# Two graph layers: row sums of the adjacency by adding DMA transfers

## The edit

From row 1 of layer 0 on, the row sums no longer come from the chunks in `raw`. GpSimd's queue reads each row's eight chunks of the adjacency from HBM a second time, even chunks into one accumulator and odd chunks into the other: the first of each overwrites, the three that follow add to what is there, each once the one before it in its accumulator has landed. VectorE waits for both, joins them by one add, and folds as before; GpSimd's next stream waits for that fold. Row 0 is summed as before. SyncE's loads from row 1 on (after the first four chunks) wait for `adj_lo` in place of the degree adds.

```diff
--- before.py
+++ after.py
@@ -73,7 +73,7 @@
         raw = sb("raw", [P, RAW, JB * WIDE])
         adj_hi = sb("adj_hi", [P, SPLIT, JB * WIDE], F32R)
         adj_lo = sb("adj_lo", [P, SPLIT, JB * WIDE], F32R)
-        deg_acc = sb("deg_acc", [P, JB * WIDE])
+        deg_acc = sb("deg_acc", [P, 2, JB * WIDE])
         deg_part = sb("deg_part", [P, WIDE])
         gath_hi = sb("gath_hi", [P, FH * WIDE], F32R)
         gath_lo = sb("gath_lo", [P, FH * WIDE], F32R)
@@ -120,7 +120,9 @@
         w_lo_ready = sem("w_lo_ready")
 
         constants_ready = sem("constants_ready")
-        deg_added = sem("deg_added")
+        deg_first_added = sem("deg_first_added")
+        deg_streamed = [sem(f"deg_streamed{s}") for s in range(2)]
+        deg_joined = sem("deg_joined")
         deg_folded = sem("deg_folded")
         deg_part_ready = sem("deg_part_ready")
         deg_quad_ready = sem("deg_quad_ready")
@@ -180,13 +182,10 @@
                 def load_row_layer0(g):
                     for k in range(CH):
 
-                        before = k - RAW
-                        if before >= 1:
-                            sp.wait_ge(deg_added, (CH - 1) * g + before)
-                        elif before == 0:
-                            sp.wait_ge(deg_added, (CH - 1) * g + 1)
+                        if same(g, 1) and k < RAW:
+                            sp.wait_ge(deg_first_added, k + RAW)
                         else:
-                            sp.wait_ge(deg_added, (CH - 1) * (g - 1) + before + CH)
+                            sp.wait_ge(lo_ready, CH * g + k - RAW + 1)
                         load_chunk(g, g, k)
                         if k == RAW - 1:
                             return_degrees(g - 1)
@@ -211,19 +210,17 @@
                 for k in range(EARLY, CH):
                     sp.dma_start(rows[:, k * JB:(k + 1) * JB, :], x_v[k]).then_inc(x_loaded[k - EARLY], 16)
                     if k >= RAW:
-                        sp.wait_ge(deg_added, max(k - RAW, 1))
+                        sp.wait_ge(deg_first_added, max(k - RAW, 1))
                     load_chunk(0, 0, k)
                     if k == 5:
                         sp.dma_start(w_raw, w_t.rearrange("l p h o -> p l (h o)")).then_inc(w_loaded, 16)
                         sp.dma_start(bias[:, :, :], biases.partition_broadcast(P)).then_inc(bias_loaded, 16)
-                with sp.Fori(1, ROWS) as g:
+                load_row_layer0(1)
+                with sp.Fori(2, ROWS) as g:
                     load_row_layer0(g)
 
                 for k in range(CH):
-                    if k < RAW:
-                        sp.wait_ge(deg_added, (CH - 1) * (ROWS - 1) + k - RAW + CH)
-                    else:
-                        sp.wait_ge(lo_ready, CH * ROWS + k - RAW + 1)
+                    sp.wait_ge(lo_ready, CH * ROWS + k - RAW + 1)
                     load_chunk(ROWS, 0, k)
                     if k == RAW - 1:
                         return_degrees(ROWS - 1)
@@ -363,28 +360,33 @@
                                             adj_hi[:, k % SPLIT, :].bitcast(F32),
                                             ALU.subtract).then_inc(lo_ready, 1)
 
-                def add_degrees(g, k):
+                def add_degrees(k):
 
                     if k == 1:
-                        if not same(g, 0):
-                            dve.wait_ge(deg_part_ready, g)
-                        nc.vector.tensor_tensor(deg_acc[:, :], raw[:, 0, :], raw[:, 1, :],
-                                                ALU.add).then_inc(deg_added, 1)
+                        nc.vector.tensor_tensor(deg_acc[:, 0, :], raw[:, 0, :], raw[:, 1, :],
+                                                ALU.add).then_inc(deg_first_added, 1)
                     elif k > 1:
-                        dve.wait_ge(deg_added, (CH - 1) * g + k - 1)
-                        nc.vector.tensor_tensor(deg_acc[:, :], deg_acc[:, :], raw[:, k % RAW, :],
-                                                ALU.add).then_inc(deg_added, 1)
+                        dve.wait_ge(deg_first_added, k - 1)
+                        nc.vector.tensor_tensor(deg_acc[:, 0, :], deg_acc[:, 0, :], raw[:, k % RAW, :],
+                                                ALU.add).then_inc(deg_first_added, 1)
 
                 def fold_degrees(g):
 
-                    dve.wait_ge(deg_added, (CH - 1) * (g + 1))
-                    nc.vector.tensor_tensor(deg_acc[:, 0:2 * WIDE], deg_acc[:, 0:2 * WIDE],
-                                            deg_acc[:, 2 * WIDE:4 * WIDE], ALU.add).then_inc(deg_folded, 1)
+                    if same(g, 0):
+                        dve.wait_ge(deg_first_added, CH - 1)
+                    else:
+                        for s in range(2):
+                            dve.wait_ge(deg_streamed[s], 16 * (CH // 2) * g)
+                        nc.vector.tensor_tensor(deg_acc[:, 0, :], deg_acc[:, 0, :], deg_acc[:, 1, :],
+                                                ALU.add).then_inc(deg_joined, 1)
+                        dve.wait_ge(deg_joined, g)
+                    nc.vector.tensor_tensor(deg_acc[:, 0, 0:2 * WIDE], deg_acc[:, 0, 0:2 * WIDE],
+                                            deg_acc[:, 0, 2 * WIDE:4 * WIDE], ALU.add).then_inc(deg_folded, 1)
                     dve.wait_ge(deg_folded, g + 1)
                     if not same(g, 0):
                         dve.wait_ge(deg_quad_ready, g)
-                    nc.vector.tensor_tensor(deg_part[:, :], deg_acc[:, 0:WIDE],
-                                            deg_acc[:, WIDE:2 * WIDE], ALU.add).then_inc(deg_part_ready, 1)
+                    nc.vector.tensor_tensor(deg_part[:, :], deg_acc[:, 0, 0:WIDE],
+                                            deg_acc[:, 0, WIDE:2 * WIDE], ALU.add).then_inc(deg_part_ready, 1)
 
                 def turn_degrees(g):
 
@@ -468,16 +470,14 @@
                         split_chunk(g, k)
                         if k == 0:
                             if degrees and not behind:
-                                add_degrees(g - 1, CH - 1)
                                 fold_degrees(g - 1)
                                 turn_degrees(g - 1)
                             split_gathered(g - 1)
+                            if same(g, 1):
+                                add_degrees(CH - 1)
                             if degrees and behind:
-                                add_degrees(g - 1, CH - 1)
                                 fold_degrees(g - 1)
                                 turn_degrees(g - 1)
-                        if k > 0 and degrees and not features:
-                            add_degrees(g, k - 1)
                         if k == 2 and degrees:
                             sum_degrees(g - 1)
                         if k == 2:
@@ -524,12 +524,12 @@
                                             feat_hi[:, blocks, :].bitcast(F32),
                                             ALU.subtract).then_inc(feat_lo_ready, 1)
 
-                add_degrees(0, 1)
+                add_degrees(1)
                 split_x(EARLY)
                 for k in range(EARLY, CH):
                     split_chunk(0, k)
                     if k > EARLY:
-                        add_degrees(0, k - 1)
+                        add_degrees(k - 1)
                     if k < CH - 1:
                         split_x(k + 1)
                 split_w(0)
@@ -578,6 +578,23 @@
                         nc.vector.scalar_tensor_tensor(shift[:, b - 2:b - 1], mean_var[:, b - 2, 0:1], -1.0,
                                                        rstd[:, b - 2:b - 1], ALU.mult,
                                                        ALU.mult).then_inc(shift_ready, 1)
+
+            @block.gpsimd
+            def _(pool):
+                def stream_degrees(g):
+                    for k in range(CH):
+                        slot = deg_acc[:, k % 2, :].rearrange("p (j i) -> p j i", j=JB)
+                        if k < 2:
+
+                            pool.wait_ge(deg_part_ready, g)
+                            pool.dma_start(slot, adj_t[g, k]).then_inc(deg_streamed[k % 2], 16)
+                        else:
+
+                            pool.wait_ge(deg_streamed[k % 2], 16 * (CH // 2 * (g - 1) + k // 2))
+                            pool.dma_start(slot, adj_t[g, k], accum_op=ALU.add).then_inc(deg_streamed[k % 2], 16)
+
+                with pool.Fori(1, ROWS) as g:
+                    stream_degrees(g)
 
             @block.tensor
             def _(pe):
```

## The program it belongs to

```python
# x: 4096 x 256, adj: 4096 x 4096, all f32
def layer0(x, adj, W, b):
    return adj @ (x @ W.T + b)

def layer1(x, adj, W, b):
    deg = adj.sum(axis=1)
    dis = (deg + 1e-8) ** (-0.5)
    h = (dis[:, None] * adj * dis[None, :]) @ x
    return h @ W.T + b

x = layernorm(x + layer0(x, adj, W0, b0))
x = layernorm(x + layer1(x, adj, W1, b1))
```

## Where the time went without the edit

| | before |
|---|---|
| time, median of 3 (lowest to highest) | 761.76 us (761.71 to 761.79) |
| profiled execution: its time / its span | 761.48 us / 759.7 us |
| busy: TensorE matmul | 746.0 us (98%) |
| busy: VectorE | 557.7 us (73%) |
| busy: ScalarE | 324.3 us (43%) |
| busy: GpSimd | 0.2 us |
| chain that ended last | TensorE 96%, DMA 1%, ScalarE 1% |
| HBM read / written | 139.26 MB / 4.26 MB, 189 GB/s over the span |
| the DMA queue of SyncE, share of 16 engines | 52.4% |

### Its profile

The page is one execution under the profiler, slowest core; times in us unless marked ns, Lnnn a source line. Parts: engine busy times, 40 slices in busy tenths (PEclk is TensorE's granted clock), DMA queues, the critical chain, the costliest instruction groups (busy, mean ns, idle before and its releaser), DMA issues.

```text
span 759.7 us, 9344 instructions
## 1 busy us (share of the span) xinstructions
PE 746.0 (98%) x3456; PEld 624.5 (82%) x3456; DVE 557.7 (73%) x591; ACT 324.3 (43%) x292; POOL 0.2 (0%) x4
## 2 busy tenths in 40 slices
PE   6999999999999999999999999999999999999996
PEld 5788888888888888888888888888888888888885
DVE  6899999888998989999799554735646455554644
ACT  5643634424353343533576344353442434334342
POOL 0000000000000000000000000000000000000000
PEclk9999999999999999999999999999999999999998
DMA  8954545545454464545456545465455645455410
GB/s 301 381 189 174 216 154 204 197 167 198 168 186 167 169 217 167 179 153 203 185 201 243 216 158 208 167 228 187 166 193 188 226 166 194 177 208 201 168 74 28
DMA packets 34084, 143.80 MB, mean 189 GB/s; under 512 B 8337, under 2 KB 16529, under 8 KB 17937
## 3 DMA queue, kind: packets, MB, share of 16 engines
q1 hardware_dynamic: 34064, 143.54, 52.4%
HBM read 139.26 MB, written 4.26 MB: 189 GB/s over the span
## 4 chain that ended last, share of the span: by engine, by line
PE 96%; DMA 1%; SPq 1%; ACT 1%; DVE 0%; issue 0%; DVEq 0%
PE gathered L587 90%; PE lin L616 6%; DMA raw<-adj_t 1%; SPq L210 0%; SPq L209 0%; ACT adj_hi L249 0%; DVE summed L564 0%; ACT done L351 0%; DVE stats L569 0%; PE gathered L616 0%; DVE mean_var L575 0%; ACT root L345 0%; SPq L212 0%; DVE rstd L572 0%; DVEq L563 0%
## 5 line engine op out<-in xcount | busy, mean ns | idle before, releaser
L362 DVE TENSOR_TENSOR adj_lo<-raw,adj_hi 128x2048 fp32r<-128x2048 f32 x126 | 288.3, 2289 | 146.2 <-ACT adj_hi L249 144.8
L249 ACT CAST adj_hi<-raw 128x2048 fp32r<-128x2048 f32 x126 | 241.2, 1914 | 316.0 <-PE gathered L587 290.8
L587 PE MATMUL gathered<-adj_hi,feat_hi 128*128 128x512 f32 x1024 | 256.6, 391 | 7.1 <-ACT adj_hi L297 6.0
L587 PE MATMUL gathered<-adj_hi,feat_lo 128*128 128x512 f32 x1024 | 255.9, 390 | 0.0
L587 PE MATMUL gathered<-adj_lo,feat_hi 128*128 128x512 f32 x1024 | 255.9, 390 | 0.0
L587 PEld LDWEIGHTS gathered<-adj_hi,feat_hi 128*128 128x128 f32 x1024 | 191.8, 189 | 46.7 <-ACT adj_hi L297 6.0
L587 PEld LDWEIGHTS gathered<-adj_lo,feat_hi 128*128 128x128 f32 x1024 | 192.8, 188 | 40.1
L587 PEld LDWEIGHTS gathered<-adj_hi,feat_lo 128*128 128x128 f32 x1024 | 192.8, 188 | 40.1
L375 DVE TENSOR_TENSOR deg_acc<-deg_acc,raw 128x2048 f32<-128x2048 f32 x48 | 109.6, 2283 | 0.0
L256 ACT CAST gath_hi<-gathered 128x1024 fp32r (+1 forms) x15 | 15.3, 1017 | 82.4 <-PE gathered L587 82.4
L410 DVE TENSOR_TENSOR gath_lo<-gathered,gath_hi 128x1024 fp32r<-128x1024 f32 x15 | 18.1, 1209 | 34.3 <-ACT gath_hi L256 34.3
(11 more groups left out here) (48 smaller groups left out, 157.3 us busy)
## 6 DMA issues: line engine op xcount, KB each, us to landing
raw<-adj_t SPq DMA_DIRECT2D x126, 1024.0 KB, 4.9
out<-done SPq DMA_DIRECT2D x7, 512.0 KB, 3.6
rows<-x SPq DMA_DIRECT2D x6, 512.0 KB, 10.2
raw<-adj_t SPq DMA_DIRECT2D x8, 256.0 KB, 4.7
rows<-x SPq DMA_DIRECT2D x8, 128.0 KB, 4.1
done<-w_t SPq DMA_DIRECT2D x1, 512.0 KB, 12.6
deg_four<-deg_turned SPq DMA_DIRECT2D x32, 2.0 KB, 1.6
out<-done SPq DMA_DIRECT2D x4, 128.0 KB, 1.7
```

The lines of the kernel that those rows point to most:

```text
L249: nc.scalar.copy(adj_hi[:, k % SPLIT, :], raw[:, k % RAW, :]).then_inc(hi_ready, 1)
L362: nc.vector.tensor_tensor(adj_lo[:, k % SPLIT, :], raw[:, k % RAW, :], adj_hi[:, k % SPLIT, :].bitcast(F32), ALU.subtract).then_inc(lo_rea ...
L587: return nc.tensor.matmul(half(gathered, parity, h, WIDE), half(feat, k * JB + j, h, P), half(adjacency, k % SPLIT, j, WIDE), start=start, ...
```

## Measured

| | before | after |
|---|---|---|
| time, median (lowest to highest) | 761.74 us (760.98 to 761.79, 4 runs) | 868.0 us (867.32 to 869.38, 4 runs) |
| ratio, 95% interval | | 1.14 (1.1382 to 1.1418) |
| span of the profiled execution | 759.7 us | 866.2 us |
| busy: TensorE matmul | 746.0 us | 766.2 us |
| busy: VectorE | 557.7 us | 466.8 us |

The kernel became 106.3 us slower, though VectorE has 91 us less to do. From the page of the changed kernel: the DMA queues, the chain that ended last, three groups of instructions and the DMA issues (KB each, us to landing).

What follows compares the result with a forecast made beforehand. It took full DMA engines to bound rows 1 to 7 of layer 0: 64 us a row with the fold's pause, 17.5 us more, 122 us in all on 762 us, so 884 us, 8 times in 10 between 802 and 975 us.

Steps and rivals of the forecast that it cites:

- Taking adds from VectorE saves nothing: Layer 0, rows 1 to 7: eight adds of 2.28 us per row leave VectorE, off the critical path, so nothing is saved.
- The engines are full near 365 GB/s, so even two plain streams would fill them: Layer 0's DMA engines: full near 365 GB/s, while two plain streams would want 361 GB/s; 2.9 us per chunk transfer.
- the forecast's cheapest row of 54 us: Low end of a changed layer 0 row, 54 to 73 us: 46 us of transfers plus the stream's pause at the fold.
- An add costs up to twice a plain transfer: Six of eight new transfers per row add into the accumulator, at 2.9 to 5.8 us of the DMA engines each.
- the forecast's middle: The 64 us taken for a changed row between 54 and 73 us, with transfers put at 46 to 64 us.
- The stream rests at the fold, about 4 us plus 4.9 us for its start: Each row's end: the next stream waits about 4 us for join and folds, then near 4.9 us to its first landing.
- VectorE's wait for the stream holds up the matmuls: Layer 0 row ends: VectorE waits for the stream's end ahead of later splits, so matmuls wait too; no separate size given.

## Afterwards

### Why the prediction was right, and where its steps missed

**The main cause.** A transfer that adds into SBUF holds the DMA engines about twice as long as one that only writes, and with eight loads, two writes and six adds in a row of 512 nodes those engines, not TensorE, set the pace of layer 0. With the adds turned into plain writes, and every byte from HBM, issue and wait kept, the kernel took 768.6 us instead of 868.0; before the change it took 761.7. So 99.4 of the 106.3 us are the price of adding. With the plain writes TensorE was again 89% of the chain that ended last. By engine time (the queue's share of the 16 engines, divided by its transfers of 1 MiB) an add took 5.12 us, a plain write 2.57 us, and a load, in a stretch of only loads and adds, 2.60 us; a row needs 8 x 2.60 + 2 x 2.57 + 6 x 5.12 = 56.7 us, and with 4.7 us lost around the fold that is the measured 61.4 us against 46.4 before. Seven rows of 15.0 us make 105 us. From fold to fold the engines' measured share agrees: 1.01 while the adding transfers run, 0.09 in the 5.6 us between them, and 0.93 over six rows of 61.4 us, which is 57.1 us of work a row.

The Trainium skill ("Collectives: The Full Stack", section on the bandwidth ceiling) puts the cost of a reducing transfer down to its two source reads, which share one ring, and gives 1.93 as measured ratio between reduce-scatter and all-gather. The trace agrees with the ratio: 5.04 us against 2.60 us in a stretch of adds and loads alone, 1.94 times. That the two reads are the reason is not shown by a run here.

**Taking adds from VectorE saves nothing: right.** TensorE was busy all of a row before. With the adding transfers made plain writes, VectorE's busy time fell from 557.7 to 466.4 us, and the kernel still got no faster.

**The engines are full near 365 GB/s, so even two plain streams would fill them: wrong.** The forecast put a plain 1 MiB at 2.9 us of the engines; full engines took 2.57 to 2.60. Its 365 GB/s came from dividing the rate of a stretch by its busy share (296 / 0.82, 172 / 0.47). With plain writes, a stretch whose DMA share was 1.01 moved 418 GB/s, and the two streams cost 7 us in all where the forecast's cheapest row of 54 us meant some 50 us. The rate of a partly busy stretch divided by its busy share was not the rate at full load.

The Trainium skill ("HBM Reference", Specifications (TRN2)) has about 358 GB/s as a core's share of HBM and about 425 for a core that streams alone, bounded by its DMA engines. The 418 GB/s are near the second.

**An add costs up to twice a plain transfer: right, at its upper end.** The ratio was 1.99 by the totals. The forecast allowed 2.9 to 5.8 us and took the middle, since no row had the price; measured were 5.12. In the forecast's middle, some 55 us of engine work a row, a ratio taken too low and a plain price taken too high offset each other, and so it lies near the measured 56.7 us by luck.

**The stream rests at the fold, about 4 us plus 4.9 us for its start: too large.** The join and two folds took 4.3 us, and 5.6 us passed from the last landing to the next issue. The landing of the first writes is no loss, since the engines work through it (share 1.01 from their issue to the end of the next stream); only 4.7 us a row lie outside the engines' work, where the forecast had 8 to 9.

**VectorE's wait for the stream holds up the matmuls: it happens, but is not the root.** VectorE waited 72.0 us before the joins and TensorE 74.1 us behind it. With that wait, the join and the folds gone and the stream whole, the kernel still took 839.5 us. The loads share the engines with the stream, byte for byte: beside adds both queues moved 4.23 MB in 30 us, one chunk each in 7.4 us, where TensorE asks for one in 5.8 (46.4 us for eight).

**Together:** 17.5 us a row were forecast and 15.0 measured; 884 us against 868.0 us. The mechanism, DMA engines filled by a second read that also adds, is the one that the runs show. That the number came so near owes something to luck: the price of an add was a middle between bounds a factor of two apart. HBM is not the limit: the same bytes moved at 418 GB/s as plain writes, and with the adds fed from a resting tile in SBUF HBM gave 44 MB less and the kernel still took 850.0 us.

### What to carry to other kernels

From what was measured here, count a 1 MiB f32 transfer that accumulates into SBUF at twice the engine time of a plain one (5.12 us reading HBM, 5.24 us reading SBUF, against 2.57 us), and add up the engine time of all queues per stage before moving work from an engine with slack. Here the DMA engines were half idle, enough for a second plain read of the matrix (768.6 us), but not for six adds in a row of eight (868.0 us). Taking work off VectorE, which didn't set the pace, gained nothing here, and its new place charged 106.3 us. And don't scale the rate of a partly busy stretch by its busy share to get the rate at full load: that gave 365 GB/s where 418 were measured.

### What the runs showed of the hardware that was not expected

- Two plain queues together drove the 16 engines to 418 GB/s, where one queue at a share of 0.82 to 0.84 moved 296 to 301.
- GpSimd spent 0.87 us on the issue of an adding transfer, and 0.53 us on a plain one from the same line.
- The two queues shared by bytes and not by time: 4.23 MB each in 30 us, at 67.8% and 35.0% of the engines. The cheaper transfers get the smaller share of time.
- TensorE stood from 234.6 to 247.7 us behind the fold. Its granted clock fell to half (1.2 of 2.4 GHz) meanwhile and came back at about 252 us, and the linear step, run mostly at that clock, took 4.9 us in place of 2.9. Rows of the changed kernel (stretch, busy us, clock, DMA share, GB/s):

```profile
235.00:240.00 5.00, 0.00 (x0) 0.00 (x0) 0.00 (x0) 0.56 (x1) 0.00 (x0) 0.85 1.02 295
240.00:243.00 3.00, 0.00 (x0) 0.00 (x0) 1.60 (x1) 1.72 (x1) 0.00 (x0) 0.50 0.60 249
...
247.00:250.00 3.00, 2.33 (x11) 2.36 (x12) 3.00 (x3) 0.00 (x0) 0.48 (x1) 0.50 0.77 246
...
252.00:255.00 3.00, 3.00 (x17) 2.60 (x16) 0.15 (x1) 0.00 (x0) 1.20 (x2) 0.97 1.05 382
```

The linear steps' matmuls were busy 124.2 us in all in place of 105.3, most of the 20 us that TensorE was busier. The chain that ended last runs through the stream in this stretch, so the slower step lay off it there.
